# Second attention: position products of both batches in one pass; last attention: sums of the probabilities of two key blocks at a time

### What is the reference?

```python
# second attention: 4 heads of 16 columns, S = 1024 tokens, D = 64
v = silu(x @ Wv + bv)
idx = S - 1 + arange(S)[None, :] - arange(S)[:, None]
rel = pos_w[idx]                                    # the same for both batches
pos_attn = einsum('nm,bmd->bnd', rel, v)            # position products
scores = where(causal, (q @ k.T / sqrt(16)) ** 2, 0)
self_attn = silu(scores) @ v                        # per head
a = concatenate([self_attn, pos_attn], axis=-1)     # then a layer norm over a
...
# last attention: 4 heads of 32 columns, N = 1024 tokens
sim = einsum('bihd,bjhd->bhij', q, k) * SCALE
attn = softmax(sim, axis=-1)
out = einsum('bhij,bjhd->bhid', attn, v)
```

### What was edited?

In the second attention v is kept as 64 columns per batch, so that one product of a key block gives the position products of both batches, 64 rows each. Sixteen of these products are made between the first four projections into PSUM tile pp[2]; ScalarE copies the result to SBUF (pos2), and per batch two products with a 0/1 matrix ("perm", 128 more columns per batch in the constants) put its rows into their places in the accumulator, ahead of the other products. In the last attention VectorE adds the probabilities of two key blocks (s3), and the products with the ones go over these sums, all but those of the last two key blocks; the ring of probabilities has eight tiles in place of four; the copy of the result is split in two and the division moves two steps later. Two small tiles of the first attention (or0, rs0) now share space with its mask, behind one more wait. The layout lines of these tiles and the removed memset of v2p are left out of the diff.

```diff
@@ -73,6 +73,7 @@
 SETTLED = 5e-7
 
 RING = 4
+P3 = 8
 S0 = 6
 ARS = 3
 KC = 8
@@ -111,7 +112,7 @@
 CST = {}
 _at = 0
 for _n, _w in (("ident", P), ("pair", P), ("krow", 1), ("bones", P), ("pair64", P), ("ones2", 2), ("causal", P), ("id2", P),
-               ("ones128", P), ("cmask", NB // 2 * FRACS), ("qlo", 1), ("id4", P), ("hmask", HEADS), ("sel", NB * P)):
+               ("ones128", P), ("cmask", NB // 2 * FRACS), ("qlo", 1), ("id4", P), ("hmask", HEADS), ("perm", B * P), ("sel", NB * P)):
     CST[_n] = (_at, _at + _w)
     _at += _w
 CST_COLS = _at
@@ -134,6 +135,8 @@
     put("id2", p[:, None] % C == p[None, :] % C)
     put("ones128", 1.0 / P)
     put("id4", p[:, None] % D3 == p[None, :] % D3)
+    into = 2 * D2 * (np.arange(C) // D2) + D2 + np.arange(C) % D2
+    put("perm", np.concatenate([(p[:, None] // C == b) & (into[p % C][:, None] == p[None, :]) for b in range(B)], axis=1))
     put("krow", (p[:, None] % C == D0))
     put("hmask", p[:, None] // D3 == np.arange(HEADS)[None, :])
     put("qlo", -(p[:, None] // 32 % 2))
@@ -270,7 +275,8 @@
         act2 = [l2(f"act2_{i}", [P, N]) for i in range(2)]
         v2b = act2[1][:, :].rearrange("p (n c) -> p n c", c=C)
         v2h = l2("v2h", [P, NB * B, HEADS, 2 * D2])
-        v2p = l2("v2p", [P, NB * B, HEADS, 2 * D2])
+        v2p = l2("v2p", [P, NB * B, C])
+        pos2 = l2("pos2", [P, N])
         g2 = l2("g2", [P, 4, 2, HALF])
         relp = l2("relp", [P, 2 * N - P])
         ac2 = [l2b(f"ac2_{b}", [P, N]) for b in range(B)]
@@ -287,7 +293,8 @@
         q3 = l4("q3", [P, B * HEADS, N], F32R)
         k3 = l4("k3", [P, B * HEADS, N], F32R)
         v3 = l4("v3", [P, B, NB, P])
-        p3 = [l4(f"p3_{i}", [P, N]) for i in range(4)]
+        p3 = [l4(f"p3_{i}", [P, N]) for i in range(P3)]
+        s3 = l4("s3", [P, 2, 2, N])
         oe3 = l4("oe3", [P, N])
         o3 = l4("o3", [P, B, N])
         ss3 = l4("ss3", [P, 2, B])
@@ -770,30 +775,38 @@
                            skip_group_check=True)
                 i.then_inc(S("l2_pv"), 1)
 
-            def l2_positions(b, a, m):
+            def l2_positions(a, m):
 
                 o = N - P - m * P + a
-                mm(acc2[b][:, a:a + HALF], v2p[:, m * B + b, :, :].rearrange("p h d -> p (h d)"), relp[:, o:o + HALF], start=(m == 0), stop=False,
-                   skip_group_check=True)
+                i = mm(pp[2][:, a:a + HALF], v2p[:, B * m:B * m + B, :].rearrange("p b c -> p (b c)"), relp[:, o:o + HALF], start=(m == 0), stop=(m == NB - 1))
+                if m == NB - 1:
+                    i.then_inc(S("l2_pos"), 1)
 
             for t in range(NT2):
                 l2_proj(t)
+                if t == 0:
+                    pe.wait_ge(S("l2_v"), 1)
+                    pe.wait_ge(S("ld_relp"), 16)
+                if t < NT2 - 2:
+                    for m in range(NB // 2):
+                        l2_positions(t // 2 * HALF, NB // 2 * (t % 2) + m)
             for w in range(B * NP2 + 1):
                 if w < B * NP2:
                     b, k = divmod(w, NP2)
                     l2_scores(2 * w)
+                    if w == 0:
+                        pe.wait_ge(S("l2_pev"), 2)
                     l2_scores(2 * w + 1)
                     if k == 0:
 
                         pe.wait_ge(S("l2_silu"), NT2 * (b + 1))
-                        if b == 0:
-                            pe.wait_ge(S("l2_v"), 2)
-                            pe.wait_ge(S("ld_relp"), 16)
-                    for a, m in POS2[len(POS2) * k // NP2:len(POS2) * (k + 1) // NP2]:
-                        l2_positions(b, a, m)
+                        for a in range(0, N, HALF):
+                            mm(acc2[b][:, a:a + HALF], K("perm")[:, b * P:b * P + P], pos2[:, a:a + HALF], start=True, stop=False, skip_group_check=True)
                     if w in STEP2:
                         l2_proj(STEP2[w])
                 if w:
+                    if w == 1:
+                        pe.wait_ge(S("l2_v"), 2)
                     l2_pv(2 * w - 2)
                     l2_pv(2 * w - 1)
 
@@ -939,6 +952,17 @@
                 i.then_inc(S("l3_s"), 1)
             l3_scores(0)
             l3_scores(1)
+
+            def l3_sums(j):
+
+                if j % (NB // 2) == 0 and j:
+                    pe.wait_ge(S("l3_oe"), 2 * (j // (NB // 2)))
+                for h in range(HEADS):
+                    if h % 2 == 0:
+                        pe.wait_ge(S("l3_add"), 2 * j + h // 2 + 1)
+                    i = mm(pp[2][D3 * h:D3 * h + D3, HALF:N], one3[:, :], s3[:, j % 2, h // 2, h % 2 * HALF:h % 2 * HALF + HALF],
+                           start=(j % (NB // 2) == 0), stop=(j % (NB // 2) == NB // 2 - 1))
+                i.then_inc(S("l3_sum"), 1)
             for u in range(len(Q3) // 2):
                 b, a, k, _ = Q3[2 * u]
                 for p in (2 * u + 2, 2 * u + 3):
@@ -948,14 +972,19 @@
                     l3_item(STEP3[u])
                 pe.wait_ge(S("l3_exp"), 2 * u + 2)
                 if k == 0 and u:
-                    pe.wait_ge(S("l3_oe"), u // NB)
-
-                for o, one in ((0, False), (HALF, True)):
-                    for h in range(HEADS):
-                        w = one3[:, :] if one else v3[:, b, k, D3 * h:D3 * h + D3]
-                        i = mm(pp[2][D3 * h:D3 * h + D3, o:o + HALF], w, p3[(2 * u + h // 2) % 4][:, h % 2 * HALF:h % 2 * HALF + HALF],
-                               start=(k == 0), stop=(k == NB - 1))
+                    pe.wait_ge(S("l3_oe"), 2 * (u // NB) - 1)
+
+                for h in range(HEADS):
+                    i = mm(pp[2][D3 * h:D3 * h + D3, 0:HALF], v3[:, b, k, D3 * h:D3 * h + D3], p3[(2 * u + h // 2) % P3][:, h % 2 * HALF:h % 2 * HALF + HALF],
+                           start=(k == 0), stop=(k == NB - 1))
                 i.then_inc(S("l3_pv"), 1)
+                if k % 2 == 0 and u:
+                    l3_sums(u // 2 - 1)
+            for k in range(2):
+                for h in range(HEADS):
+                    i = mm(pp[2][D3 * h:D3 * h + D3, HALF:N], one3[:, :], p3[(len(Q3) - 4 + 2 * k + h // 2) % P3][:, h % 2 * HALF:h % 2 * HALF + HALF],
+                           start=False, stop=(k == 1))
+            i.then_inc(S("l3_sum"), 1)
 
 
             pe.wait_ge(S("l3_o"), 2 * B)
@@ -1091,6 +1120,7 @@
             def l0_out(e):
 
                 act.wait_ge(S("l0_pv"), next(g for g in HALF_END if HALF_END[g] == e) - LAG0)
+                act.wait_ge(S("l0_bt"), 10)
                 if e >= 2:
                     act.wait_ge(S("l0_o"), 2 * e - 2)
                     act.wait_ge(S("l0_ym"), e - 1)
@@ -1144,9 +1174,9 @@
 
             layer_norm(0)
             act.wait_ge(S("l2_vb"), 1)
-            act.wait_ge(S("l2_zero"), 2)
-            for j, t in enumerate((v2h, v2p)):
-                A_(t[:, :, :, D2 * j:D2 * j + D2], v2b.rearrange("p n (h d) -> p n h d", d=D2), ACT.Silu).then_inc(S("l2_v"), 1)
+            act.wait_ge(S("l2_zero"), 1)
+            A_(v2p[:, :, :], v2b, ACT.Silu).then_inc(S("l2_v"), 1)
+            A_(v2h[:, :, :, 0:D2], v2b.rearrange("p n (h d) -> p n h d", d=D2), ACT.Silu).then_inc(S("l2_v"), 1)
 
             def l2_silu(t):
                 b, n, h = TASKS2[t]
@@ -1159,6 +1189,10 @@
 
             for t in range(NT2):
                 l2_silu(t)
+                if t >= NT2 - 2:
+                    a = (t - NT2 + 2) * HALF
+                    act.wait_ge(S("l2_pos"), t - NT2 + 3)
+                    A_(pos2[:, a:a + HALF], pp[2][:, a:a + HALF], ACT.Copy).then_inc(S("l2_pev"), 1)
             for u in range(len(U2) + 1):
                 if u < len(U2):
                     b, hp, m, a, z = U2[u]
@@ -1249,9 +1283,10 @@
             ring = [pp[0], pp[1]]
             for p in range(len(Q3)):
                 act.wait_ge(S("l3_s"), p + 1)
-                if p >= 4:
-                    act.wait_ge(S("l3_pv"), p // 2 - 1)
-                A_(p3[p % 4][:, :], ring[p % 2][:, :], ACT.Exp).then_inc(S("l3_exp"), 1)
+                if p >= P3:
+                    act.wait_ge(S("l3_pv"), (p - P3) // 2 + 1)
+                    act.wait_ge(S("l3_add"), 2 * ((p - P3) // 4) + p % 2 + 1)
+                A_(p3[p % P3][:, :], ring[p % 2][:, :], ACT.Exp).then_inc(S("l3_exp"), 1)
                 if p % 2 and p // 2 - 1 in STEP3:
                     l3_hi(STEP3[p // 2 - 1])
             act.wait_ge(S("l3_o"), 2 * B)
@@ -1665,18 +1700,40 @@
             dve.wait_ge(S("l3_rep"), 1)
             for i in range(NI3):
                 l3_lo(i)
+
+            def l3_add(j):
+
+                for hp in range(2):
+                    dve.wait_ge(S("l3_exp"), 4 * j + 3 + hp)
+                    if j >= 2:
+                        dve.wait_ge(S("l3_sum"), j - 1)
+                    nv.tensor_tensor(s3[:, j % 2, hp, :], p3[(4 * j + hp) % P3][:, :], p3[(4 * j + 2 + hp) % P3][:, :], ALU.add).then_inc(S("l3_add"), 1)
+
+            def l3_take(g):
+
+                dve.wait_ge(S("l3_pv"), NB * (g + 1))
+                if g:
```

(33 more changed lines are left out.)

### What does the profiler show before the change?

The page is one execution under the profiler, slowest core; times in us unless marked ns, Lnnn a source line. Parts: engine busy times, 40 slices in busy tenths (PEclk is TensorE's granted clock), DMA queues, the critical chain, the costliest instruction groups (busy, mean ns, idle before and its releaser), DMA issues.

```text
span 786.9 us, 9487 instructions
## 1 busy us (share of the span) xinstructions
PE 645.0 (82%) x3866; PEld 422.7 (54%) x3866; DVE 343.1 (44%) x624; ACT 340.2 (43%) x523; POOL 28.0 (4%) x28
## 2 busy tenths in 40 slices
PE   2799984695776989987799999999586999994484
PEld 2455543352363433454699999999463443331352
DVE  5956886753236323123544444330464253203403
ACT  2465452210035888842433333330265775650272
POOL 2800000000100000000000000000000000000000
PEclk9679997697957999985599999999896999996688
DMA  7020001770210000000001111200000000000000
GB/s 275 29 93 2 1 2 30 289 276 0 94 64 0 1 0 1 0 1 1 0 27 56 55 54 55 55 28 1 1 0 1 1 1 1 1 1 3 0 1 27
DMA packets 9840, 30.01 MB, mean 38 GB/s; under 512 B 1728, under 2 KB 2496, under 8 KB 9536
## 3 DMA queue, kind: packets, MB, share of 16 engines
q1 hardware_dynamic: 8784, 28.04, 10.3%
q10 hardware_dynamic: 1008, 1.30, 0.5%
HBM read 28.82 MB, written 0.52 MB: 37 GB/s over the span
## 4 chain that ended last, share of the span: by engine, by line
PE 68%; DVE 19%; ACT 7%; issue 5%; DMA 1%; DVEq 0%; ACTq 0%
PE pp L877 8%; PE pp L870 7%; PE pp L956 7%; PE pp L699 4%; PE pp L938 4%; PE pp L769 3%; PE pp L707 2%; PE pp L841 2%; PE pp L776 2%; PE pp L759 2%; PE pp L842 2%; PE pp L621 2%; DVE q L1662 2%; PE pp L725 2%; PE pp L600 2%
## 5 line engine op out<-in xcount | busy, mean ns | idle before, releaser
L1254 ACT ACTIVATE p<-pp 128x1024 f32<-128x1024 f32 x64 | 62.0, 1022 | 38.3 <-PE pp L938 38.3
L1607 DVE TENSOR_TENSOR wbl<-pp,wbh 128x512 fp32r<-128x512 f32 x64 | 39.9, 684 | 82.5 <-ACT wbh L1213 82.4
L1213 ACT ACTIVATE wbh<-pp 128x512 fp32r<-128x512 f32 x64 | 33.4, 602 | 93.4 <-PE pp L842 93.3
L1168 ACT ACTIVATE g<-pp 128x1024 f32<-128x1024 f32 (+3 forms) x48 | 39.0, 812 | 18.2 <-PE pp L759 18.1
L938 PE MATMUL pp<-q,k 128*128 128x512 f32 x128 | 40.1, 436 | 6.3 <-DVE k L1662 6.1
L554 PE MATMUL pp<-xst,wl 128*128 128x512 f32 x68 | 36.5, 537 | 9.4 <-DVE one L1631 3.8
L877 PE MATMUL pp<-wbh,tzh 128*128 128x256 f32 (+1 forms) x192 | 43.2, 279 | 0.0
L877 PE MATMUL pp<-wbl,tzh 128*128 128x256 f32 (+1 forms) x192 | 43.2, 279 | 0.0
L1567 DVE TENSOR_TENSOR g<-g,cst 128x256 f32<-128x256 f32 x32 | 13.6, 426 | 67.5 <-ACT g L1176 67.4
L877 PE MATMUL pp<-wbh,tzl 128*128 128x256 f32 (+1 forms) x192 | 42.4, 275 | 0.0
L938 PEld LDWEIGHTS pp<-q,k 128*128 128x128 f32 x128 | 22.3, 196 | 36.1 <-ACT p L1254 18.2
(11 more groups left out here) (312 smaller groups left out, 1354.0 us busy)
## 6 DMA issues: line engine op xcount, KB each, us to landing
spec<-in_spec SPq DMA_DIRECT2D x16, 576.0 KB, 4.8
mraw<-in_mix SPq DMA_DIRECT2D x1, 4480.0 KB, 13.1
tz<-in_phi SPq DMA_DIRECT2D x16, 256.5 KB, 3.6
tz<-in_phi SPq DMA_DIRECT2D x16, 256.0 KB, 3.2
wraw<-in_proj SPq DMA_DIRECT2D x1, 1312.0 KB, 14.0
relp<-in_posw SPq DMA_DIRECT2D x1, 960.0 KB, 4.5
cst<-in_cst SPq DMA_DIRECT2D x1, 907.5 KB, 11.4
mask<-in_mask ACTq DMA_DIRECT2D x1, 736.0 KB, 10.0
```

What stands on the lines that cost most here:

```text
L1254: A_(p3[p % 4][:, :], ring[p % 2][:, :], ACT.Exp).then_inc(S("l3_exp"), 1)
L1607: nv.tensor_tensor(wbl[kc % 2][:, n, :, :, :].rearrange("p n a k e -> p (n a k e)"), banks[q % 4], wbh[kc % 2][:, n, :, :, :].bitcast(F32) ...
```

### How long did it take before?

| what | value |
|---|---|
| time, median of 3 runs | 790.64 us (789.56 to 791.15) |
| the profiled execution's own time | 788.76 us, its span 786.9 us, mean granted clock 0.881 |
| TensorE (PE) busy | 645.0 us, 82% of the span |
| VectorE (DVE) busy | 343.1 us, 44% |
| ScalarE (ACT) busy | 340.2 us, 43% |
| L776 position products, 64 instructions | 32.5 us busy |
| L956 products with the ones, 256 instructions | 33.4 us busy |
| L956 products with v, 256 instructions | 34.1 us busy |
| L938 scores of the last attention, 128 instructions | 40.1 us busy |
| L1254 exponentials, 64 | 62.0 us busy, 1022 ns each |
| L1662 low parts of q (16) and of k (8) | 1285 ns and 1292 ns each |
| L1677 reciprocals, 4 | 3353 ns each |
| loop of the second attention | from 246 to 341 us of the span |
| loop of the last attention | from 598 to 707 us of the span |

### Faster or slower?

The edit cost 0.61% of the run time.

With the change the kernel takes 794.39 us (median of 14 runs, 791.11 to 797.2), before 789.81 us (14 runs, 786.22 to 791.67): ratio 1.0061, 95% interval 1.0044 to 1.0079. By the medians it is slower by 4.6 us, by the ratio by 4.8 us. The profiled execution of after has a span of 791.8 us, 4.9 us more than before.

The account below looks back on a forecast made before the run. The prediction took TensorE and ScalarE to bound the second attention's loop, and TensorE the last attention; 790.6 - 1 (second attention) - 8 (last attention) = 781.6 us, given as 782 us, 774 to 789.5 in 8 of 10 cases.

Parts of the forecast that it names:

- The step that failed: Second attention's loop: TensorE and ScalarE bound each other; with 27.5 us leaving and 3.4 us entering, about 83 us, from 95.
- The step on the start of the loop: Second attention: 13.8 us of position products plus about 2.5 us at low clock, 5.00 us idle before; second scores about 11 us later.
- The steps on the last attention: Last attention: TensorE is the chain; 14 us of products go, three things take back part, split copy returns 1; about 8 us less.
- 14 us of products with the ones: Last attention: half of these products go, 0.93 us in every second step, 14 us over 15 pairs.
- 3 us for the two score tiles: Last attention: short steps, two exponentials and the ring of two PSUM tiles cost about 0.2 us a pair, 3 us.
- 4 us for VectorE: Last attention: low parts and a reciprocal stand ahead of additions that TensorE waits for, costing 4 us.
- plus 1 us: Last attention: the split copy gives about 1 us back.
- The strongest way to the other side: Position products at low clock, 27 us; VectorE's order costs 10 us: second attention loses 8, last gains 2, 797 us; slower overall 0.08.
- The term that turned the sign: Second attention's loop: expected to shorten to about 83 us where it took 95.

### Why was the prediction wrong?

The forecast was 782 us (774 to 789.5) and faster; the kernel before took 789.8 us and the changed one 794.4 us, 4.6 us slower. The main cause: the second attention now makes 16 position products between its first projections, which puts off its score loop by 12 us, and the loop from which 32 of them were taken is not shorter (96.2 us after, 94.1 us before). The last attention gave 9 us, which did not cover it.

The step that failed is the one on that loop. The prediction said that TensorE and ScalarE bound it together, so that with 27.5 us of position products gone and 3.4 us of placing added it would fall from 95 to about 83 us, ScalarE's busy 77.4 us and its gaps. It was read from busy time and not from waits. The runs showed a ring in its place, in which each engine waits for the other in turn. TensorE works in the order of its program: scores, position product, then the products with the gated scores of the step before, which wait for ScalarE's silu and VectorE's mask, and only then the next scores, for which ScalarE waits. The position product stood in the wait for the gate. With 28 of the 32 position products left out of the kernel before, and nothing added anywhere, the time stayed (792.4 us against 790.8, ratio 1.0018, interval 0.9999 to 1.0038); TensorE's wait for the mask ahead of the products with the gated scores grew from 6.6 to 16.7 us. With, besides, these products taken one step later, so that they no longer hold up the next scores, the loop fell from 92.2 to 85.8 us and the time to 783.95 us, at a granted clock that was no higher (0.88 and 0.96 in its two halves, 0.91 and 0.96 without the later products). The 12 us by which the loop was to shrink were thus a gain that the loop, in this order of the program, could not give.

The Trainium skill, page "PSUM — Partial Sum Buffer", section "Engine vs sequencer instructions", says that matmuls start and complete in program order and that ScalarE's queue is strictly first in, first out. The trace agrees for TensorE: in batch 1 of the changed kernel the products that wait for the mask begin at 318.36 us, after 1.16 us of idle, and the next scores, which need none of them, at 319.34 us, although ScalarE had freed their tile by 318.67 us. So TensorE, busy for 86.4 of the 94 us of the loop before, was still not what bounded it.

The step on the start of the loop held in its size, and only in part in its mechanism. The prediction had the second scores about 11 us later: 16.3 us of added products less the 5.00 us for which TensorE had idled ahead of these scores. They stood at 257.92 us in place of 246.08, 11.8 us later. The added products did delay them. Four position products held TensorE for 6.70 us at the low clock and for 3.43 us, by the chain of waits, at the full one: 1.68 and 0.86 us each, 17.0 us for the 16. With 14 of the 16 left out of the changed kernel the stretch fell from 28.6 to 17.5 us and the time from 794.4 to 785.0 us. For the distance of two single products of N columns the Trainium skill, "TensorE: Matmul & The Clock Gate", section "Back-to-back issue gap", has the formulas N / 1.2 ns at the low clock and N / 2.4 + 2.5 ns at the full one; for 512 columns that is an estimate of 427 and 216 ns, a ratio of 1.98. The trace agrees in the ratio, 1.95 for the position products, and for the instructions of the projections also in the size: they began 0.43 us apart at the low clock and 0.23 us apart at the full one.

The idle time of 5.00 us ahead of the second scores did not pay for this. It was a wait for the last k of the batch, at the end of the chain of projection, silu and split; products set between the projections lengthen that chain and leave the wait behind it, 3.86 us in the trace after, so that it gave 1.1 us. That the sum came out near all the same was in part luck. From the first projection to the end of the first scores TensorE took, without the position products, 7.7 us in place of 11.3 (229.34 to 254.05 us less 17.0; 229.75 to 241.08 us). There 20 of the 24 projection instructions ran 0.23 us apart, where before 18 or so had run 0.43 us apart, and TensorE's gaps between them shrank from 0.94 to 0.54 us: with the position products in between it was busy throughout from 238 to 248 us, at a granted clock of 1.00, after 0.50 from 228 to 238 us. 17.0 - 3.6 - 1.1 gives the 12.2 us by which this stretch grew.

The steps on the last attention held, but for the size of one term. The prediction had 8 us less: 14 us of products with the ones, less 3 us for the two score tiles, less 4 us for VectorE, plus 1 us. Measured were 9.1 us in the traces, and with this half of the change alone 782.2 us against 790.8 (ratio 0.9903, 0.9869 to 0.9936). The chain of waits of after in batch 1, start, us, what (L951 scores, L978 products with v, L963 products of the ones with the sums):

```profile
665.80 1.13 PE pp L951 x4
666.93 0.99 PE pp L978 x8
667.93 1.30 PE pp L951 x4
669.23 0.99 PE pp L978 x8
670.22 0.86 PE pp L963 x8
671.08 1.12 PE pp L951 x4
```

Two steps take 5.28 us (665.80 to 671.08), where they took 2 x (1.14 + 1.85) = 5.98 us in the trace of before: 0.70 us a pair, the predicted 0.93 less 0.2, and the 1.30 us of the second scores shows the 0.2 us that they wait for an exponential. VectorE's order costs about 2 us, half of the 4 us that were put on it. In batch 0 the first eight steps take 24.2 us (616.48 to 640.63), the next eight, with the reciprocal and the low parts ahead of additions, 28.6 us (to 669.23), 4.4 us more; one more group of sums accounts for 0.86 of that, which leaves 3.6 us. But in the trace of before the same steps took 27.6 and 28.9 us (products with v at 603.75, 631.30 and 660.20 us), so 1.3 us of the difference was there already, and the change added 2.2 us, by one trace of each kernel. The trace of after shows the knot:

```profile
648.16 3.35 DVE L1725 RECIPROCAL oe<-oe 128x512 f32<-128x512 f32 x1
...
652.27 1.29 DVE L1697 SCALAR_TENSOR_TENSOR k<-pp,n,k 64x1024 fp32r<-64x1024 f32 x1
...
653.61 0.50 PE L559 MATMUL pp<-xst,wl 128*128 128x512 f32 x1 [0.82 <-DVE k L1697]
...
663.62 2.19 PE L963 MATMUL pp<-s,one 128*32 128x512 f32 x8 [0.67 <-DVE s L1710]
```

A projection waits 0.82 us for the low part of k, which stood behind the reciprocal, and a group of sums waits for its addition.

The strongest way to the other side that was named, position products wholly at the low clock and VectorE holding up TensorE by 10 us, is not the way it went: only the first four ran at the low clock. (Its own sum has a slip: 27 us less the 5 us of idle and the 12 us of the loop make a loss of 10 us for the second attention, not 8.) The term that turned the sign was the shorter loop, for which no other outcome had been named.

### What carries over to other kernels?

When two engines hand work to each other in a loop, a high busy share of each does not bound the loop; look at what stands between one engine's wait and its next hand-over, and ask whether the work to be removed lies ahead of a wait that ends at the same time without it. The cheap test is to leave the work out and add nothing: here one such run, 792.4 us against 790.8 us, showed that 24 us of products weighed nothing. Work that fills such a wait is free where it stands, and half of it moved to the head of a chain of projections costs most of its time: 17.0 us of products put the loop off by 12 us.

### What did the runs show that was not expected?

An idle time just ahead of an instruction does not offer its length to work placed earlier in the chain that it waits for: 5.00 us of idle took up only 1.1 us of 17.0 us of added products. And stretches of the program that no kernel changed, from the end of the second attention to the first scores of the last, took 257.5, 256.2, 254.9, 257.4, 257.4 and 256.1 us in the six traces (before, after, the last attention's half alone, 28 position products left out of the kernel before, 14 left out of the changed one, and 28 left out with the products with v one step later), so that a single trace does not carry a difference of 2 us.
